# Row maxima of attention scores on a compact layout: four row groups of 32 partitions, own loads, slots by query tile

### What is the reference?

```python
xn = _layernorm(x)
# attention
q, k, v = (xn @ W.T + b).reshape(B, T, H, D)       # for Wq, Wk, Wv
scores = einsum('bqhd,bkhd->bhqk', q, k) * attn_scale[0]
scores = where(mask, -inf, scores)                 # qb >= kb and idx_k - idx_q - 2*(kb - qb) >= 1, chunks of 64
attn = softmax(scores)
att = einsum('bhqk,bkhd->bqhd', attn, v).reshape(B, T, C) @ Wo.T + bo
# experts
probs = softmax(xf @ Wr); scores, experts = top_k(probs, 2); scores /= scores.sum(-1)
y_fb = gelu(xf @ fw1 + fb1) @ fw2 + fb2
for e in range(8):                                 # rank by token, the first CAP = 320 are kept, the others get y_fb
    idx = nonzero(keep, size=CAP)
    y = y.at[idx].add((gelu(xf[idx] @ W1[e] + b1[e]) @ W2[e] + b2[e]) * w_e[idx])
return x + att + y
```

### Which lines change?

The maxima stage gets its own operand tiles `mq` and `mk`. A product of parts now takes 32 rows per head (two parts of 16 rows against two parts) where it took 72, and four heads stand side by side in the partitions, one in each group of 32 rows. Each batch is loaded by 16 transfers of 64 KB in place of 6 of 384 KB; the first two batches are loaded at the end of the first stage. `qp_d` stores one more block (part 1, then parts 0 to 2, then 0 and 1). The 72-row operands of the attention stage for batches 0 and 1 are loaded in the middle of the maxima stage. Batches go in order 0 to 7. Slots are cut by query tile, so that a slot has two blocks of 512, four of 384 and 128, or four of 256 columns, and two mask matmuls. ScalarE copies 14 of 20 slots (three `cp` buffers), VectorE reduces 6 directly; three pairs of PSUM banks rotate over all slots. Expert weights are loaded ahead of the rows, and the experts' output is stored by SyncE, with a wait two experts later, in place of GpSimd. The loops over batches are unrolled. The clearing of `xg_d` uses another buffer as its source, `v_s` and `g1` are laid out anew (two heads share 27 columns of `v_s`) and set up at the start of the third stage.

```diff
-QBLOCKS = 2 * NPARTS - 1
+QBLOCKS = 2 * NPARTS
+MLOADS = 16
...
+        mq = sb("mq", [P, 2, G, T], BF16, c=c12)
+        mk = sb("mk", [P, 2, G, T], BF16, c=c12)
...
+        def load_m(sp, n):
+            for hq in range(G):
+                heads = slice(G * hq, G * (hq + 1))
+                for a in range(2):
+                    rows, slot = slice(32 * hq + 16 * a, 32 * hq + 16 * (a + 1)), n % 2
+                    q0, k0 = (n * QBLOCKS + 1 - a) * P, n * NPARTS * P
+                    sp.dma_start(mq[rows, slot, :, :].rearrange("r g t -> r (g t)"),
+                                 qp_d[q0:q0 + 2 * P, :].rearrange("(r h) t -> r h t", h=H)[:, heads, :]
+                                 .rearrange("r g t -> r (g t)")).then_inc(b_ld[slot], 16)
+                    sp.dma_start(mk[rows, slot, :, :].rearrange("r g t -> r (g t)"),
+                                 kp_d[k0:k0 + 2 * P, :].rearrange("(r h) t -> r h t", h=H)[:, heads, :]
+                                 .rearrange("r g t -> r (g t)")).then_inc(b_ld[slot], 16)
...
                 for k in range(2):
-                    sp.wait_ge(s_st[k], 48 * (B // 2) + 1)
+                    sp.wait_ge(s_st[k], 64 + 1)
+                    load_m(sp, k)
+                for k in range(2):
+                    sp.wait_ge(s_st[k], 64 * (B // 2) + 1)
                     sp.wait_ge(s_xst[k], 16 * (B // 2) + 1)
...
-                sp.wait_ge(s_clq, 4)
-                load_qk(sp, B - 2, 0, b_ld[0])
-                sp.wait_ge(s_xgz, 32)
...
         NS = H * 10 // 8
-        HS = NS // 4
+        NY = 14
+        NX = NS - NY
+        HY = NY // 2
+        RS = 3
+        NCP = 3
...
-        def slot_bank(s):
-
-            return 4 if s % 2 else 2 * (s // 2 % 2)
+        ORDER = [s for j in range(NX) for s in (2 * j, 2 * j + 1, NY + j)] + list(range(2 * NX, NY))
+        def slot_blocks(s):
+            out = []
+            if s < 8:
+                for b in range(2):
+                    out.append((b, 2 * (s % 2) + b, s // 2, 0, 0, 4, 0))
+            elif s < 16:
+                for qt, at in ((1, 0), (3, 3)):
+                    for b in range(2):
+                        out.append((b, 2 * (s % 2) + b, (s - 8) // 2, qt, qt, 4 - qt, at))
+            else:
+                for j in range(2):
+                    for b in range(2):
+                        out.append((b, 2 * (s % 2) + b, 2 * ((s - 16) // 2) + j, 2, 2, 2, 2 * j))
+            return out
+        def slot_bank(n, t):
+            return 2 * ((n * NS + t) % RS)
...
+                def next_m(p):
+                    sp.wait_ge(b_s, (p - 1) * NS)
+                    load_m(sp, p)
+                def store_y(e):
+                    j = e % 2
+                    sp.wait_ge(s_y2c, e + 1)
+                    sp.dma_start(y_d[e * CAP:e * CAP + 2 * P, :].rearrange("(s p) c -> p s c", p=P),
+                                 y_s[:, j, 0:2, :]).then_inc(s_ys[j], 16)
...
+                expert_weights(0)
+                expert_weights(1)
+                for p in (2, 3):
+                    next_m(p)
...
+                sp.wait_ge(s_clq, 4)
+                for k in range(2):
+                    load_qk(sp, k, k, a_ld[k])
+                next_m(4)
+                next_m(5)
...
+                sp.wait_ge(s_sc, 16 * TOPK * NT)
+                expert_rows(0)
+                expert_rows(1)
+                for e in range(2, E):
+                    sp.wait_ge(s_y2, e - 1)
+                    expert_weights(e)
+                    expert_rows(e)
+                    store_y(e - 2)
+                    if e == 3:
+                        next_m(6)
+                    if e == 5:
+                        next_m(7)
...
+                def reduce_slot(n, t):
+                    s = ORDER[t]
+                    dve.wait_ge(b_s, n * NS + t + 1)
+                    bank = slot_bank(n, t)
+                    dve.tensor_reduce(blkmax[:, n % 2, s * 8:s * 8 + 8],
+                                      pm[:, bank:bank + 2, :].rearrange("p a (b c) -> p (a b) c", c=P),
+                                      AX.X, ALU.max).then_inc(b_m, 1)
...
+                def maxima(n, extra):
+                    if n:
+                        finish(n - 1, -1)
+                    for t in range(NS):
+                        if t % 3 == 2:
+                            j = t // 3
+                            reduce_slot(n, t)
+                            halve(n, 2 * j)
+                            halve(n, 2 * j + 1)
+                            if n:
+                                finish(n - 1, j)
+                            if j == 4:
+                                fold(n, 0, 0)
+                            if j == 5:
+                                fold(n, 0, 1)
+                                fold(n, 0, 2)
+                        if t in extra:
+                            extra[t]()
...
+                def copy_slot(n, t):
+                    y = n * NY + ORDER[t]
+                    act.wait_ge(b_s, n * NS + t + 1)
+                    if y >= NCP:
+                        act.wait_ge(b_h, y - NCP + 1)
+                    bank = slot_bank(n, t)
+                    act.activation(cp[:, y % NCP, :, :],
+                                   pm[:, bank:bank + 2, :].rearrange("p a (b c) -> p (a b) c", c=P), ACT.Copy).then_inc(b_cp, 1)
...
+                def scores(n, t):
+                    g = n * NS + t
+                    if g >= RS:
+                        m, u = divmod(g - RS, NS)
+                        s = ORDER[u]
+                        if s < NY:
+                            pe.wait_ge(b_cp, m * NY + s + 1)
+                        else:
+                            pe.wait_ge(b_m, m * NX + s - NY + 1)
+                    s, bank, fresh = ORDER[t], slot_bank(n, t), set()
+                    for b, hq, hg, qt, kt, m, at in slot_blocks(s):
+                        rows = slice(32 * hq, 32 * (hq + 1))
+                        pe.matmul(pm[:, bank + b, at * P:(at + m) * P], mq[rows, n % 2, hg, qt * P:(qt + 1) * P],
+                                  mk[rows, n % 2, hg, kt * P:(kt + m) * P],
+                                  start=b not in fresh, stop=False, skip_group_check=True)
+                        fresh.add(b)
+                    for b in range(2):
+                        d = pm[:, bank + b, :].rearrange("p (n c) -> p n c", c=P)[:, diagonals(s), :]
+                        mm = pe.matmul(d, ident_bf[:, :], hide[:, :].unsqueeze(1).to_broadcast([P, 1 if s < 8 else 2, P]),
+                                       start=False, stop=True, skip_group_check=True)
                     mm.then_inc(b_s, 1)
...
+        VPAIR, VROW = 3 * (D + 1), 3 * (D + 1) * (H // 2)
+        v_s = sb("v_s", [P, 2, TPB * VROW + 16], c=c2)
+        g1 = sb("g1", [P, 2, TOPK, TPB, P], c=c2)
```

More of the change, by code:

```diff
@@ L168, in moe_attention_kernel @@
         s_c1 = sem("mask_chain")
-        s_clr = sem("buffers_cleared")
+        b_st = [sem(f"b_shift_stored{i}") for i in range(2)]
         s_clq = sem("ones_rows_filled")
@@ L744, in _ @@
[L744 to L758, removed]
@@ L766, in _ @@
                     sp.dma_start(xT2[:, k, :], xnT_d[:, k * T:(k + 1) * T]).then_inc(a_ld[k], 16)
[L767 to L773, removed]
+                sp.wait_ge(s_sc, 16 * TOPK * NT)
[10 more added lines that the diff above has]
+                        next_m(7)
+                for k in range(2):
+                    sp.wait_ge(b_st[k], 16)
+                    load_shifts(sp, k, k)
+                store_y(E - 2)
+                store_y(E - 1)
+                for k in range(2):
+                    sp.wait_ge(s_ys[k], 32 * (E // 2))
             @block.gpsimd
             def _(pool):
[L777 to L781, removed]
                 pool.wait_ge(s_ix, 1)
@@ L809, in _ @@
                         base(2 * i + k, Count(b_base, (2 * i + k) * BASE))
[L811 to L820, removed]
@@ new lines, in halve, with fold @@
+                def halve(n, y):
+                    dve.wait_ge(b_cp, n * NY + y + 1)
+                    if n >= 1 and y % HY == 0:
+                        dve.wait_ge(b_q, 3 * (2 * (n - 1) + y // HY) + 1)
+                    dve.tensor_tensor(half[:, y // HY, y % HY, :, :], cp[:, (n * NY + y) % NCP, :, 0:P // 2],
+                                      cp[:, (n * NY + y) % NCP, :, P // 2:], ALU.max).then_inc(b_h, 1)
+                def fold(n, h, step):
+                    done = 3 * (2 * n + h) + step
+                    if done:
+                        dve.wait_ge(b_q, done)
@@ new lines, in fold, with row_maxima @@
+                        dve.tensor_reduce(own, eighth[:, :, :, :], AX.X, ALU.max).then_inc(b_q, 1)
+                def row_maxima(n):
+                    dve.wait_ge(b_q, 6 * n + 6)
+                    dve.wait_ge(b_m, NX * (n + 1))
+                    if n:
+                        dve.wait_ge(b_sh, n)
+                    heads = negm[:, :, :].rearrange("p (q g) t -> p g q t", g=G)
```

(108 more changed lines are left out.)

302 lines of the change are left out of this document (92 added, 210 removed).

### What does the profiler show before the change?

The page is one execution under the profiler, slowest core; times in us unless marked ns, Lnnn a source line. Parts: engine busy times, 40 slices in busy tenths (PEclk is TensorE's granted clock), DMA queues, the critical chain, the costliest instruction groups (busy, mean ns, idle before and its releaser), DMA issues. The chain is left out here.

```text
span 544.8 us, 11481 instructions
## 1 busy us (share of the span) xinstructions
PE 454.3 (83%) x3735; PEld 277.0 (51%) x3735; DVE 396.6 (73%) x804; ACT 318.8 (59%) x380; POOL 248.0 (46%) x260
## 2 busy tenths in 40 slices
PE   1789970579999933998999964999998999999994
PEld 0466640447867722776677752244444434443442
DVE  7988864599999950996788880557767776677774
ACT  1377740145565621555365643588886888888780
POOL 7521201006777778771100103762717274756571
PEclk9899995569999975999799995599999999999997
DMA  7545558713765605738476110037374654747101
GB/s 203 204 168 193 193 186 182 159 35 89 194 132 114 139 3 146 152 93 195 96 171 138 60 26 20 25 81 153 86 143 102 120 124 91 169 93 152 36 1 39
DMA packets 39614, 64.12 MB, mean 118 GB/s; under 512 B 7915, under 2 KB 32445, under 8 KB 37549
## 3 DMA queue, kind: packets, MB, share of 16 engines
q1 hardware_dynamic: 33548, 59.48, 45.3%
q0 software_dynamic: 4736, 3.93, 3.0%
q10 hardware_dynamic: 1296, 0.30, 0.3%
HBM read 49.77 MB, written 19.69 MB: 127 GB/s over the span
## 5 line engine op out<-in xcount | busy, mean ns | idle before, releaser
L1350 ACT ACTIVATE pb<-ps 128x1024 f32<-128x1024 f32 x160 | 155.4, 1024 | 35.3 <-PE ps L1468 35.3
L1382 DVE TENSOR_TENSOR pb<-pb,keep_min 128x512 f32<-128x512 f32 (+1 forms) x160 | 106.7, 678 | 68.0 <-ACT pb L1350 67.7
L1014 ACT ACTIVATE cp<-pm 128x1024 bf16<-128x1024 f32 x80 | 81.9, 1024 | 91.0 <-PE pm L1081 87.3
L889 DVE TENSOR_REDUCE blkmax<-pm 128x8 f32<-128x1024 f32 x80 | 97.5, 1218 | 44.7 <-PE pm L1081 43.9
L1074 PE MATMUL pm<-kT,qT 72*128 72x128 bf16 (+3 forms) x704 | 102.9, 275 | 22.3 <-DMA kT<-kp_d 20.1
L1468 PE MATMUL ps<-qT,kT 74*128 74x384 bf16 (+3 forms) x512 | 98.5, 314 | 7.8 <-ACTq L1340 7.2
L1486 PE MATMUL po<-pb,v_s 128*32 128x512 f32 (+3 forms) x1024 | 91.4, 454 | 0.7 <-DVE pb L1382 0.7
L786 POOL DMA_INDIRECT xg_d<-xn_all,idx x64 | 63.8, 997 | 53.4 <-DVEq L966 34.2
L1074 PEld LDWEIGHTS pm<-kT,qT 72*128 72x128 bf16 x704 | 60.0, 101 | 53.8 <-issue 39.1
L1316 POOL DMA_INDIRECT g<-y_d,idx_s x64 | 70.7, 1105 | 24.2 <-issue 17.1
L1468 PEld LDWEIGHTS ps<-qT,kT 74*128 74x128 bf16 x512 | 38.5, 100 | 83.4 <-ACT pb L1350 48.9
(11 more groups left out here) (147 smaller groups left out, 593.1 us busy)
## 6 DMA issues: line engine op xcount, KB each, us to landing
qT<-qp_d SPq DMA_DIRECT2D x42, 384.0 KB
kT<-kp_d SPq DMA_DIRECT2D x42, 384.0 KB
w_s<-in_L_ffn_W_dram SPq DMA_DIRECT2D x16, 256.0 KB, 3.1
qp_d<-parts SPq DMA_DIRECT2D x8, 384.0 KB, 2.6
kp_d<-parts SPq DMA_DIRECT2D x8, 384.0 KB, 3.2
xT<-xnT_d SPq DMA_DIRECT2D x12, 256.0 KB, 10.5
x_all<-in_L_attn_x_dram SPq DMA_DIRECT2D x4, 512.0 KB, 4.7
xnT_d<-xnT SPq DMA_DIRECT2D x8, 256.0 KB, 3.2
```

The source lines that it names most:

```text
L889: dve.tensor_reduce(blkmax[:, k, s * 8:s * 8 + 8], pm[:, slot_bank(s):slot_bank(s) + 2, :].rearrange("p a (b c) -> p (a b) c", c=P), AX.X, ...
L1014: act.activation(cp[:, (s // 2) % 2, :, :], pm[:, 4:6, :].rearrange("p a (b c) -> p (a b) c", c=P), ACT.Copy).then_inc(b_cp, 1)
L1350: act.activation(pb[:, r, :], ps[:, s:s + 2, :].rearrange("p a c -> p (a c)"), ACT.Exp).then_inc(a_e, 1)
L1382: dve.tensor_tensor(v, v, m, ALU.min).then_inc(a_m, 1)
```

### How fast was the old version?

| | us |
|---|---|
| time, median of 3 (lowest to highest) | 549.18 (547.45 to 549.46) |
| the profiled execution, its own time | 546.39 |
| its span in the profile | 544.8 |
| PE, DVE, ACT, POOL busy | 454.3, 396.6, 318.8, 248.0 |
| first and last score matmul of the maxima stage start at | 99.5, 321.2 |
| SyncE issues the first q, k load of that stage at | 80.96 |
| SyncE issues the loads of the first expert (after the scatter) at | 208.91 |

### What happened to the run time?

The kernel now needs 3.1% less time.

The changed kernel takes 535.28 us, the median of four executions (529.46 to 541.47), against 548.44 us: a ratio of 0.9686 with a 95% interval of 0.9619 to 0.9754. On a second chip it took 532.34 us against 546.64, a ratio of 0.9721 (0.9648 to 0.9793). The profiled execution took 529.46 us with a span of 527.7 us, 17.1 us less than the span before. Executions of one and the same kernel differ by up to 12 us with the granted clock, and the ratios leave the disturbed ones out, so a ratio is not that of the two medians beside it.

What follows compares the result with a forecast made beforehand. The maxima stage was taken as bound by its start, the gate of scattered expert rows, then TensorE in four expert batches; 549 - 13 (gate) - 10 (expert batches) = 526 us, range 511 to 541.

Steps and rivals of the forecast that it cites:

- Start: Opening of the maxima stage: smaller loads ahead of the barrier gain about 8 us, not 20, as 32 issues hold SyncE.
- Routing: Batch 0: VectorE loses two to three 1.22 us reductions, gains some 0.44 us halvings before routing ends; 5 us gained.
- Gate: Middle of the maxima stage, TensorE's wait for scattered expert rows: opens about 13 us earlier, moving with start and batch 0.
- Expert batches: Four TensorE-bound batches behind the gate: 64 paired score matmuls replace 88, 40 masks replace 64; 2.5 us each, 10 in all.
- The wait on `y_s`: Expert batches: earlier stores remove 5.9 us of waits, counted as part of the 10 us there.
- Attention stage unchanged: Attention stage, after the maxima stage: left unchanged, no gain or loss counted.
- The way to the other side: Expert batches: ScalarE's copies wait for halvings, delay GELUs; 31 us a batch for 27, about 552 us; slower given 0.07.

Runs made afterwards that it cites:

- both profiles: The changed kernel's first profiled execution, and one from running it again with no edit on a second chip: 532.34 us, 0.9721 of the kernel before.

### Why was the prediction right in sum and wrong in its terms?

The prediction was 526 us (511 to 541), from 13 us at the gate of the expert batches, where TensorE waits for the scattered rows, and 10 us in those batches; measured were 535.28 us and 532.34 us on two chips, 0.9686 and 0.9721 of the time before. Direction and range held; the terms did not, and that the sum came out within the range was in part luck: of the 23 us the gate gave 4 to 5 and the new score matmuls nothing in a settled expert batch (one that waits for nothing from DRAM), while 4 us came from the handover to the attention stage, which the prediction had at nothing.

**The main cause** of the measured gain, as far as a run isolates one, is a part that the prediction counted only in passing, the experts' output stored by SyncE in place of GpSimd. With this alone in the old kernel the time was 539.76 us, 0.9825 (0.9755 to 0.9894) of before, about half of the whole. Its trace shows where: VectorE's 5.1 us wait for the old store goes, the expert batches, from the gate to the last score matmul, shrink from 107.6 to 102.9 us, and the handover to the attention stage from 13.4 to 8.2 us. In the old kernel GpSimd's last store landed at 326.8 us, and only then came its draining instruction for the barrier, which took 6.6 us, while the other engines stood there from 328.4 us on; without the store GpSimd gets it over at 239 to 246 us, beside other work. The second part is the earlier start with the shorter way to the scatter: 9.2 us by the first scattered row, of which 3.8 to 5.4 reach the gate. The 32-row score matmuls gave a settled batch nothing: the last two batches took 47.1 us before and 47.1 and 47.0 after. All that the four expert batches gave lies in the first two, 60.5 us before, 55.6 with the store alone, 57.7 and 51.2 in the changed kernel.

**Start, 8 us forecast, 4.2 measured: mis-sized.** The limit was named rightly, the 32 loads of the first two batches that SyncE issues in front of the barrier. But from 77.9 us on they follow one another every 0.46 us and more, not every 0.4, with two loads of x behind them, so that the barrier opens at 95 us and not at 91. With 16 of them moved behind the barrier the stage starts at 88.8 us, and the kernel takes 521.74 us (0.9505).

**Routing, 5 us forecast, 5.0 measured.** From the first score matmul to the first scatter 25.1 us became 20.1, in both profiles. The terms were not quite those forecast: ahead of the scatter VectorE makes 4 direct reductions in place of 7 and 6 halvings as before, and 2.1 us of further folding that stood there now come later.

**Gate, 13 us earlier forecast, 3.8 to 5.4 measured: the step that failed** was, beside the start, that the rest of the way, from first scatter to rows, would stay as long as it was. It grew. GpSimd's 64 transfers took 84.2 us in place of 82.1, and SyncE's wait for the scattered rows ended 4.9 to 6.6 us after GpSimd had finished, in place of 1.2. Before, the transfers were nearly idle there (0.02 busy from 196 to 204 us); after, the operands of the attention stage, of batch 4 and of batch 5 kept them 0.8 to 0.95 busy. Moving the 4.7 MB of attention operands away did not help (rows issued at 205.3 us, with the loads of batch 5 still in front); putting the rows ahead of the loads of batch 5 moved the gate: rows issued at 202.1, gate at 204.7 us, though the kernel's time, 528.91 us (0.9694), can't be told from that of the changed kernel. On this the Trainium skill, page "DMA: Bandwidth & Descriptors", section "Queues, rings and completion order", says that each of the 16 engines takes turns between the queues that it has work for. GpSimd's rows have a queue of their own, and the trace agrees in so far as packets of both queues start in every microsecond from 196 to 204 us; but the last scattered rows landed only together with the last of SyncE's loads in front of them, at 204.7 us in one profile and 206.7 in the other.

**Expert batches, 2.5 us each forecast from the scores, 0 measured: failed.** A settled batch took 24.6 us before and 24.5 after. The price of the scores by their busy time, 12.9 us a batch, was the wrong price: from first score to first mask they take 8.8 us a batch, and a slot saves only 0.12 us there, 2.4 us a batch. Of this, 0.05 us a slot on average goes at the return to 32-row operands, and the masks, fewer but longer, save nothing. The larger part goes twice a batch: the copies that ScalarE took over stand in front of the turned expert rows, which TensorE then waits for, 0.6 us each time. With these rows copied first a settled batch took 23.5 us, which shows this part; the other is read off the trace, and no run takes it away alone. On it the Trainium skill, page "TensorEngine Tiling (Array Packing)", section "Key Properties", says that a change of the tiling mode drains TensorE; the trace agrees in the slots behind an expert's first layer, with 0.44 us of idle weight loading in front of the scores where it had been 0.17, and 0.21 in front of the masks where none had been listed.

**The wait on `y_s`, the experts' output, 5.9 us, forecast to go: right in part**, it went down to 4.5 and 1.5 us in the two profiles, and to 0.8 with the store alone. But it had been counted as part of the 10 us of the batches, and the store's second place, the barrier in front of the attention stage, was not seen in the profile before, though the trace had it: 8.6 us without work for GpSimd behind its last store.

**Attention stage unchanged: right.** The first profile showed 4.8 us less; the second showed 209.8 us, as before (210.2). The difference is when the clock rises after the stage's first matmul, 5 us later in the one, 20 us in the other and in the kernel before.

**The way to the other side**, ScalarE's copies stretching an expert batch to 31 us, did not come, though copies in front of other work are there on a small scale as the 0.6 us for the turned rows.

Open are how much the store gives inside the changed kernel (no run puts it back on GpSimd there), what of the 2.8 to 9.3 us that the first two expert batches gave is the store's and what the clock's, which differs there between the two profiles, the size of the gain beyond the start when the loads of batch 1 move behind the barrier (10.6 us in all, 6.6 at the start), and why the clock comes back at such different times.

### What carries over to other kernels?

An earlier start is worth at the next gate only what the way between them leaves: ask what the loads that now come earlier will do to the transfers just when the gate's data are landing, and put the loads that a gate waits for ahead of those that have time (here the gate came 3.5 to 5.1 us earlier by it). Before pricing a faster instruction by its busy time, take the distance between starts over a whole slot, with the changes of mode that come with it, and look for what now stands in front of whom on the engine that took over the work. When a change has many parts, look through the small ones for a wait in front of a barrier; here one moved store gave about half of the whole gain, and the new layout's matmuls nothing in a settled batch. Let an engine finish its last work of a stage early when entering the barrier takes it long itself.

### What did the runs show of the hardware that was not expected?

With 32-row score matmuls that run one after the other, between the same masks and expert matmuls, TensorE's granted clock stayed at 0.50, the 1.2 GHz level, through the whole maxima stage, though the engine was busy for 100 us of 100 from 300 us on; with the same matmuls in pairs on two row groups it was at 1.00 in settled stretches. This made a kernel that differs only in which heads share a slot 31% slower (695.16 against 532.34 us). The clock after an idle stretch of equal length came back after 5 us in one execution and after 20 us in another of the same kernel. And GpSimd's draining instruction in front of a barrier took 6.6 us behind its last store in the kernel before, and 5.3 us in the kernels without that store; those of the other engines at the same barrier took 0.34 us or less.
